# First attention's output projection in three parts over three consecutive units

### What is the reference?

```python
# x: (4, 256, 256), ctx_2048: (4, 256, 256); first attention: 16 heads, 4 key/value heads, head size 128
def _L0_attn_ref(x, Wq, Wk, Wv, Wo, gq, gk):
    q = rms_norm((x @ Wq).reshape(Bx, Sx, H, D), gq)
    k = rms_norm((x @ Wk).reshape(Bx, Sx, KV, D), gk)
    v = (x @ Wv).reshape(Bx, Sx, KV, D)
    ...
    out = jnp.einsum('bhqk,bkhd->bqhd', attn, v).reshape(Bx, Sx, H * D)
    return out @ Wo

x = x + _L0_attn_ref(_layernorm(x), ...)        # self-attention, the stage of the change
x = x + _L0_xattn_ref(_layernorm(x), ctx, ...)  # all 1024 rows against all 1024 context rows
x = x + _L0_ffn_ref(_layernorm(x), ...)
```

### Which lines change?

The 48 matmuls of Y(t) are cut by heads into 4, 6 and 6 (12, 18 and 18 matmuls), issued as y0, y1 and Y at slots 13, 14, 15 of the batch, at slots 4, 5, 6 of the next one, and at 65, 66, 67 for the last. The PSUM sum stays open over the three. y0 waits for the ring bank, each part for the heads it reads, and only the last counts the bank as filled. Only the last part has a turn in the ring. y0 and y1 stand behind the other items of their slots, and the last part ahead of them.

```diff
+    YC = 3
+    Y_HEADS = [H * i // YC // 2 * 2 for i in range(YC + 1)]
+    y_part = {f"y{i}": i for i in range(YC - 1)}
+    y_part["Y"] = YC - 1
...
-        slots[s0 + 13].append(("Y", b * QT))
-        slots[min(s0 + UNITS + 4, NU + 3)].append(("Y", b * QT + 1))
...
-    order = pro + [it for s in sorted(slots) for it in slots[s]]
+    for b in range(B):
+        for t, c in ((b * QT, b * UNITS + 13), (b * QT + 1, min((b + 1) * UNITS + 4, NU + 1))):
+            for i in range(YC - 1):
+                slots[c + i].append((f"y{i}", t))
+            slots[c + YC - 1].insert(0, ("Y", t))
+    order = pro + [it for s in sorted(slots) for it in slots[s] if y_part.get(it[0], YC) >= YC - 1]
...
-        def y(t):
+        def y(t, i):
             it = ("Y", t)
-            wait_free(pe, it)
             b, qt = divmod(t, QT)
-            pe.wait_ge(wo_ready, 4)
-            pe.wait_ge(oT_ready, b * UNITS + (qt + 1) * PAIRS)
-            for h in range(H):
+            if i == 0:
+                wait_free(pe, it)
+                pe.wait_ge(wo_ready, 4)
+            pe.wait_ge(oT_ready, b * UNITS + qt * PAIRS + Y_HEADS[i + 1] // 2)
+            for h in range(Y_HEADS[i], Y_HEADS[i + 1]):
                 for o, w in ((oT_hi, wo_hi), (oT_hi, wo_lo), (oT_lo, wo_hi)):
                     ins = pe.matmul(ring_of(it)[:, 0:D], o[:, h, qt * P:(qt + 1) * P], w[:, h, :],
                                     start=(h == 0 and o is oT_hi and w is wo_hi), stop=(h == H - 1 and o is oT_lo))
-            ins.then_inc(ring_filled, 1)
+            if i == YC - 1:
+                ins.then_inc(ring_filled, 1)
```

More of the change, by code:

```diff
@@ L1683, in item @@
                 kT_(it[1])
-            elif it[0] == "Y":
-                y(it[1])
+            elif it[0] in y_part:
+                y(it[1], y_part[it[0]])
             elif it[0] == "R":
```

### What does the profiler show before the change?

The page is one execution under the profiler, slowest core; times in us unless marked ns, Lnnn a source line. Parts: engine busy times, 40 slices in busy tenths (PEclk is TensorE's granted clock), DMA queues, the critical chain, the costliest instruction groups (busy, mean ns, idle before and its releaser), DMA issues.

```text
span 607.5 us, 14324 instructions
## 1 busy us (share of the span) xinstructions
PE 490.4 (81%) x5046; PEld 366.7 (60%) x5046; DVE 470.2 (77%) x888; ACT 452.0 (74%) x1164; POOL 195.7 (32%) x359
## 2 busy tenths in 40 slices
PE   3788998989889989876877877787776777886887
PEld 1566885889679957665555555555545555555445
DVE  5678858685768576877688999989898989987654
ACT  5598977587859756766179898888888888888432
POOL 2345545155415444453111221212221212121333
PEclk9999999999999989999689899979998989878799
DMA  8640000000000300000000000000000000000001
GB/s 276 192 140 2 2 2 1 2 3 1 2 1 2 122 2 2 2 2 0 1 1 3 2 1 1 2 2 2 1 2 1 1 3 2 2 1 2 1 19 52
DMA packets 10246, 12.97 MB, mean 21 GB/s; under 512 B 748, under 2 KB 8000, under 8 KB 10176
## 3 DMA queue, kind: packets, MB, share of 16 engines
q1 hardware_dynamic: 10176, 12.06, 6.1%
HBM read 11.01 MB, written 1.05 MB: 20 GB/s over the span
## 4 chain that ended last, share of the span: by engine, by line
PE 34%; issue 31%; DVE 14%; ACT 10%; POOL 9%; DMA 1%; POOLq 0%; DVEq 0%; SPq 0%; ACTq 0%
PE bank L1443 7%; PE bank L1513 6%; POOL xbias L633 4%; PE bank L1556 4%; ACT levels L874 3%; PE big L1761 2%; PE big L1528 2%; PE big L1543 2%; PE big L1669 2%; DVE xmax L1217 2%; PE bank L1620 2%; DVE pT_lo L1028 2%; PE bank L1500 1%; PE bank L1777 1%; PE bank L1717 1%
## 5 line engine op out<-in xcount | busy, mean ns | idle before, releaser
L874 ACT ACTIVATE levels<-big,xbias,xq_scale 128x1024 uint16<-128x1024 f32 x128 | 154.1, 1204 | 40.3 <-POOL xbias L633 38.8
L1217 DVE TENSOR_REDUCE xmax<-big 128x1 f32<-128x1024 f32 x128 | 156.2, 1222 | 25.2 <-PE big L1669 24.0
L1669 PE MATMUL big<-q_parts,q_rows 96*128 96x512 bf16 x256 | 84.2, 414 | 57.1 <-ACT levels L874 51.4
L633 POOL TENSOR_SCALAR xbias<-xmax,xq_scale 128x1 f32<-128x1 f32 x128 | 37.0, 289 | 207.0 <-DVE xmax L1217 201.8
L1717 PE MATMUL bank<-identB,levels 128*128 128x128 bf16 x1024 | 84.8, 230 | 0.7 <-ACT levels L874 0.7
L562 POOL TENSOR_TENSOR probs<-probs,rsum 128x256 f32<-128x256 f32 (+1 forms) x64 | 53.0, 828 | 96.4 <-DVE rsum L1019 96.3
L1729 PEld LDWEIGHTS bank<-xnT_hi,levelsT 128*128 128x128 bf16 x1024 | 46.0, 99 | 34.2 <-issue 7.1
L759 ACT ACTIVATE probs<-big,ebias,rq 128x128 f32<-128x128 f32 (+1 forms) x128 | 64.7, 519 | 2.3 <-DVE ebias L1011 2.1
L1669 PEld LDWEIGHTS big<-q_parts,q_rows 96*128 96x128 bf16 x256 | 16.8, 102 | 80.5 <-ACT levels L874 73.2
L1717 PEld LDWEIGHTS bank<-identB,levels 128*128 128x128 bf16 x1024 | 64.0, 103 | 1.5 <-ACT levels L874 0.8
L1320 DVE CAST levelsT<-bank 128x1024 bf16<-128x1024 uint16 x80 | 54.5, 681 | 2.2 <-PE bank L1717 2.2
(11 more groups left out here) (195 smaller groups left out, 1280.6 us busy)
## 6 DMA issues: line engine op xcount, KB each, us to landing
stage<-in_L_attn_Wq SPq DMA_DIRECT2D x4, 512.0 KB, 7.8
q_parts<-in_L_attn_Wo SPq DMA_DIRECT2D x1, 2048.0 KB, 15.7
stage<-in_L_ffn_w SPq DMA_DIRECT2D x2, 640.0 KB
ctx_sb<-in_ctx SPq DMA_DIRECT2D x1, 1024.0 KB, 6.1
out<-x_sb SPq DMA_DIRECT2D x8, 128.0 KB, 1.7
x_sb<-in_x SPq DMA_DIRECT2D x1, 768.0 KB, 10.6
stage<-in_L_ffn_w SPq DMA_DIRECT2D x1, 682.0 KB, 6.8
stage<-in_L_attn_Wk SPq DMA_DIRECT2D x1, 512.0 KB, 4.0
```

The lines of the kernel that those rows point to most:

```text
L633: pool.tensor_scalar(xbias[:, n % 4, :], xmax[:, n % 4, :], xq_scale[:, t % 2, h:h + 1], LN255, ALU.mult, ALU.add).then_inc(xbias_ready, 1)
L874: act.activation(levels[:, n % 3, :], ps_x[n % 2][:, :, :].rearrange("p a b -> p (a b)"), ACT.Exp, bias=xbias[:, n % 4, :], scale=xq_scale ...
L1217: dve.tensor_reduce(xmax[:, n % 4, :], ps_x[n % 2][:, :, :].rearrange("p a b -> p (a b)"), AX.X, ALU.max, negate=True).then_inc(xmax_ready, 1)
L1669: ins = pe.matmul(ps_x[n % 2][:, c, :], q_rows[:, t % 2, h, :], k_rows[:, h // 2, c * 512:(c + 1) * 512], start=True, stop=True)
```

### How fast was the old version?

| what | value |
|---|---|
| time, median of 3 | 606.22 us (604.71 to 612.0) |
| profiled execution, span | 607.5 us |
| first attention in it | to about 303 us |
| TensorE busy, whole span | 490.4 us (81%), 5046 matmuls |
| VectorE busy | 470.2 us (77%) |
| ScalarE busy | 452.0 us (74%) |
| GpSimd busy | 195.7 us (32%) |
| share of the chain that ended last | PE 34%, issue 31%, DVE 14%, ACT 10%, POOL 9% |

### What was predicted before the run?

Where the change acts, TensorE's instruction order was taken to bound the kernel. Terms of 4.5 + 2 - 2 - 0.5 = 4 us, three quarters reaching the end, gave 603.0 us, 8 in 10 between 598.5 and 607.5.

### Faster or slower?

The edit saved 0.52% of the run time.

| | before | after |
|---|---|---|
| time, median of 18 runs each | 608.17 us (604.13 to 612.0) | 604.88 us (601.79 to 607.99) |
| ratio of the runs | | 0.9948, 95% interval 0.9927 to 0.9968 |
| profiled execution, span | 607.5 us | 602.3 us |

The change saves half a per cent, 0.0052 x 608.17 = 3.2 us, with an interval of 1.9 to 4.4 us. The two profiled spans differ by 5.2 us, more than the medians do. Of these, 0.47 us stood there before the first slot, 3.86 us came in the slots of the first attention that the change reaches, and 0.9 us behind them, where the kernels are the same; the seven profiles of this document differ by up to 3.1 us in that last part.

A forecast was written before the change was run, and what follows sets the result against it.

The forecast's parts named there:

- A filled wait is worth its length: Batch 0's first block, behind slots 14 and 15: TensorE waits of 0.30 and 1.26 us should vanish, 1.5 us won.
- The same for batch 2: First blocks of batches 1 and 2: the same 1.5 us each as in batch 0, 4.5 us for the three.
- Batch 3: Last batch, slots 63 and 64: about 2 us of waits of 0.81 and 1.69 us go; context-item wait costs about 0.5 us.
- The second blocks: Slots 4 to 6: nothing gained; y0 waits for VectorE to read V's bank, 0.7 us lost in each of three, 2 us.
- Its way to a slower kernel: Bank takeovers in slots 4 and 52 cost 1.5 us and more each, VectorE's backlog takes the rest; end about 609 us.
- The last projection gains nothing: End of first attention: projection done at about 302 us, but VectorE, in two maxima until 303.4 us, reads it only then.
- The sum: Whole kernel: 4.5 + 2 - 2 - 0.5 = 4 us faster, three quarters expected to reach the end.
- the discount for a loaded VectorE: Whole kernel: only three quarters of the 4 us reach the end, as VectorE is itself not far from full.

### Why the forecast of a small gain was right, and where its terms were not

**The main cause.** The kernel became 0.52% faster (ratio 0.9948, 0.9927 to 0.9968; 3.2 us) because parts of the projection now stand in slots where TensorE had stood idle before the next product with V, waiting for VectorE to write pT_lo, the low half of the probabilities. In batches 0 and 1 this won 1.92 and 1.91 us. With the same block cut in two but put into slots where TensorE is full, 0.66 us was lost per batch; with it moved whole into one of the waiting slots, 0.77 us was won: it filled the wait of 1.26 us there, but waits of 0.30 and 0.49 us then stood in the slots behind its old place, where there had been one of 0.30. So it is neither the cut nor the move but the number of waits that get work to fill them. With only the first blocks in parts the kernel took 601.28 us against 608.51 (0.9900, interval 0.9861 to 0.9939), with only the second blocks in parts 608.91 (1.0017, 0.9988 to 1.0045): the gain comes from the first blocks. Not all of those 7.2 us are the change: by the starts of the slots (the first mask matmul of each) the first blocks in parts won 4.2 us, a stretch of low clock that this kernel missed 1.75 us more, and for the rest no run shows a cause.

**A filled wait is worth its length: right, but read too low.** The forecast took the two idle times shown in batch 0, 0.30 and 1.26 us, as 1.5 us per batch (they add up to 1.56); measured were 1.92 and 1.91 in batches 0 and 1. Slot 15 without its part shrank from 2.17 to 1.70 us, 0.47 for a wait shown as 0.30, and slot 16 from 3.41 to 1.97, 1.44 for 1.26. Each wait cost about 0.17 us more than it shows. That is close to the difference between a matmul's shown 0.27 us and the 0.11 us after which the next one starts in a stream, 0.16 us: the idle time is counted only from the shown end of the last matmul. The Trainium skill, page "TensorE: Matmul & The Clock Gate", section "Step-by-step: what each phase is for", says that one matmul's drain overlaps the next one's fill, so that a stream pays the columns only; the trace agrees, with 0.11 against 0.27 us.

**The same for batch 2: wrong, and the largest miss.** The forecast gave batch 2's first block the 1.5 us of the batches before it. It lost 1.33 us. Its slots 46 and 47 already hold the context transposes and projections, so the kernel before had no wait in slots 45 to 48 that a part could have filled. And the ring had turned: there the bank of y0, the first part, was that of the item just ahead of it, and it waited 1.41 us for ScalarE to read it. With this projection in two parts, so that its bank was an older one, that wait was gone and the stretch went from 1.33 us lost to 0.25 us won. The rows that the forecast used were of batch 0, and the list of items of slots 45 to 47 would have shown both.

**Batch 3: right.** About 2 us were forecast for the first block's parts less 0.5 us for y0's wait behind the context items, 1.5 us. That wait is shown as 0.40 us, and its slot, without the part in it, grew by 0.58 us. The stretch from slot 56 to the first maxima of the cross attention won 1.68 us. 0.27 and 0.36 us of it also came in the two kernels where the first block of batch 3 stood as before, so some 1.4 us are the parts'.

**The second blocks: the sum was too dark, and the mechanism only half right.** The forecast was 0.7 us lost in each of three, 2 us, as y0 must wait for VectorE to read V out of the bank it takes over; no row stood behind the 0.7. It held that TensorE hardly waits in slots 4 to 6, so that nothing could be won there. Measured were -0.87, +0.65 and -0.35 us, 0.6 us lost in all. In batch 0 y0 had no wait for its bank; the loss is that K's transposes now wait 1.00 us for K's norm, which the whole block ahead of them had hidden. In batch 1 the forecast wait is there, 1.51 us, but the parts behind it fill a wait before the weight transposes (1.06 us) and two before products with V (0.31 and 0.19 us), and the stretch is 0.65 us shorter all the same. In batch 2 no projection of V stands there: the bank was that of a context item which ScalarE reads, y0 waited 2.55 us, and the time was only 0.35 us worse, as the waits of 0.26, 1.21 and 0.39 us in the three slots behind it are gone. With two parts in place of three in the second blocks, batch 1's lost 1.08 us, as the part missing from slot 38 uncovered the weight transposes' wait (1.55 us). A block that stands in a slot is not only work, it is also cover for what follows it. The forecast priced neither what the old place had covered nor the waits other than those for pT_lo in the new one. Its way to a slower kernel, takeovers of 1.5 us and more and an end at 609 us, had the length of two waits right (1.51 and 2.55 us), but not their net price. As the three together still cost 0.6 us, the slots speak for cutting the first blocks alone (4.2 us won against 3.6 us).

**The last projection gains nothing: right.** Its last matmul started at 294.89 us and VectorE read it at 299.10, where before it was 302.10 and 303.41 us: it only lies ready longer, since VectorE reads it after its two maxima, which wait for the quantisation of V. With it whole the last stretch won 1.73 us, in parts 1.68 us.

**The sum.** Forecast were 4 us by the terms and three quarters of it, about 3 us, in the time. By slot starts the first attention became 3.86 us shorter, of which 0.25 us is a stretch of low clock that fell elsewhere: 3.6 us. That the terms met this owes something to luck, to misses of opposite sign: 2.8 us too much gain in batch 2's first block, against 0.8 us too little in batches 0 and 1 and 1.4 us too much loss in the second blocks. The times show 3.2 us (1.9 to 4.4), which leaves room both for the whole 3.6 us and for three quarters of it, so whether the discount for a loaded VectorE is due can't be told from them. Within the first attention no row bears it out: with only the first blocks in parts the lead of 1.91 us stood unchanged from slot 17 to slot 29. The forecast stood at 603.0 us against a measured 604.88; the forecast began from a median of three runs, 606.22, where 18 gave 608.17.

**What stays open.** Why TensorE's clock falls to 1.2 GHz for some microseconds between 215 and 235 us in one kernel and not in another. The stretch came after a wait of 2.04 us in the kernel before, while after the same wait of 2.03 us in the kernel with two parts in slots 11 and 12, and of 1.96 us in two others, the clock stayed full. It moves 1.5 to 1.7 us about, and no run here settles what decides it. Nor does one settle why the last stretch, from slot 63 to the first maxima, is about 0.3 us longer in the kernel before than in those where nothing of batch 3's first block was changed.

The open sum in PSUM cost nothing that the rows show beyond the takeover. In this kernel the bank of a projection is written by no other item between its parts. The Trainium skill, page "PSUM — Partial Sum Buffer", section "The four PSUM rules", says that two sums open at once in one bank and quadrant can't both start with the flag that clears it; no run here tried it.

### What carries over to other kernels?

In an in-order pipeline, movable work is worth the waits that it fills, each at most once: cut a long block into as many parts as there are waiting slots within reach (finer cuts were not tried here). Before moving a block, list for every instance of it what stands in the new slots and what the block had covered in the old one; instances of one loop differ. When work takes over a ring bank earlier than before, look up whose bank it is and when its reader is done: the waits were 0.40 to 2.55 us here, and the one of 1.41 us, with no other wait behind it for the parts to fill, cost 1.33 us net.

### What did the runs show that I had not expected?

The two waits of TensorE that could be taken apart cost 0.17 us more each than the idle time shown for them. Slot times repeated within 0.02 us between different programs, while whole runs of one program spread over 8 us, so comparing the starts of slots settled differences of 0.3 us that no median could. And one wait often hid another: a wait of 2.55 us before the projection cost 0.35 us, as 1.86 us of waits behind it went.
